# A fused gated cross-attention and mixture-of-experts kernel: attention scores from each head's own 32 rows, one maximum for two heads, and a regrouped order in each unit

## The edit

- Both kinds of score matmuls take only the head's own 32 rows of `qs` or `q2` and of `ks`, and matmuls that follow each other belong to different heads, rows and PSUM banks. `kz`, its clearing, its DMAs and their waits are gone; `ks` has four buffers instead of two.
- The two banks are one tensor `ps_s`; a pair of heads fills both, and one reduction reads both (128x1024 in place of two of 128x512).
- The order within a step is another one on TensorE, VectorE and ScalarE. The outputs of unit c - 1 are turned and normalized in step c and not in step c + 1; there is one step fewer. The values' projection and the turned outputs go to PSUM of `ps_qk` and no longer to the score banks.
- All weights are loaded during the attention, four parts at a time, in a loop without the kz DMAs between them.

```diff
--- before.py
+++ after.py
...
-        w_at = -(-nc.sbuf_base // 32) * 32
         w_sb = sb("w_sb", [P, E * EW])
-        kz = nc.alloc_sbuf_tensor_at("kz", [P, 4, 4, L], F32R, offset=w_at + (E - 1) * EW * 4)
...
-        ks = sb("ks", [P, 2, L], F32R)
+        ks = sb("ks", [P, 4, L], F32R)
...
-        bank = [stack.enter_context(nc.psum_tensor(f"bank{i}", [P, 512], F32)) for i in range(2)]
+        ps_s = stack.enter_context(nc.psum_tensor("ps_s", [P, 2, 512], F32))
+        bank = [ps_s[:, i, :] for i in range(2)]
         ps_st = stack.enter_context(nc.psum_tensor("ps_st", [P, 4, 512], F32))
         ps_qk = stack.enter_context(nc.psum_tensor("ps_qk", [P, 2, L], F32))
         ps_x = stack.enter_context(nc.psum_tensor("ps_x", [P, 2, L], F32))
         ps_m = ps_x[:, 1, :]
-        ps_v = bank[1][:, 0:L]
-        ps_t = bank[0][:, 0:L]
+        ps_v = ps_qk[:, 0, :]
+        ps_t = ps_qk[:, 1, :]
...
-        STEPS_TAIL = range(22, 36)
+        STEPS_TAIL = range(22, 35)
...
-            def spread_k(p, c):
-                slot = c % 4
-                if isinstance(p, int) and c == 0:
-                    sp.wait_ge(S["kz_zero"], 1)
-                reach(sp, "stacks_done", 4, p, c + 1)
-                for h in range(4):
-                    rows = slice(32 * h, 32 * h + 32)
-                    src = ks[rows, c % 2, :].bitcast(F32)
-                    sp.dma_start(kz[rows, slot, h, :].bitcast(F32), src).then_inc(kz_in[slot], 16)
...
-            def load_weights(p, c):
...
-                sp.dma_start(dst, src).then_inc(S["w_in"], 16)
-            parts = (E - 1) * W_PARTS
-            for c in range(4):
-                spread_k(0, c)
-                if c == 0:
-                    rest = cx_sb[:, L:].rearrange("p (t l) -> p t l", l=L)
-                    sp.dma_start(rest, cx_v[:, 1:, :]).then_inc(S["cx_in"], 16)
-                load_weights(0, c)
-            with sp.Fori(0, parts // 4 - 1) as p:
-                for c in range(4, 8):
-                    spread_k(p, c)
-                    load_weights(p, c)
-            for c in range(parts, NU):
-                spread_k(0, c)
-            sp.wait_ge(S["st_done"], 2 * NU)
-            sp.dma_start(w_sb[:, parts * WP:].rearrange("p (n f) -> p n f", f=WP),
-                         wts[parts:].rearrange("n p f -> p n f")).then_inc(S["w_in"], 16)
+            rest = cx_sb[:, L:].rearrange("p (t l) -> p t l", l=L)
+            sp.dma_start(rest, cx_v[:, 1:, :]).then_inc(S["cx_in"], 16)
+            for part in range(E * W_PARTS):
+                if part % 4 == 0:
+                    sp.wait_ge(S["stacks_done"], part // 2 + 2)
+                sp.dma_start(w_sb[:, part * WP:(part + 1) * WP], wts[part]).then_inc(S["w_in"], 16)
...

...
+            def exponents(p, c, pair):
+                reach(act, "st_done", 16, p, 2 * c + pair + 1)
+                if pair == 0:
+                    reach(act, "pv_done", 8, p, c - 1)
+                nc.scalar.activation(
+                    es[:, c % 2, 2 * pair:2 * pair + 2, :, :].rearrange("p h k q -> p (h k q)"),
+                    ps_st[:, 2 * pair:2 * pair + 2, :].rearrange("p h f -> p (h f)"),
+                    ACT.Exp, scale=float(D) ** -0.5).then_inc(S["exp_done"], 1)
...
+                if is_unit(c):
+                    exponents(p, c, 0)
...
+                move_values(p, c)
+                if is_unit(c):
+                    exponents(p, c, 1)
...
-            def maxima(p, v, h):
-                if h < 3:
-                    reach(dve, "s_done", 24, p, 3 * v + h + 1)
-                else:
-                    reach(dve, "s3_done", 8, p, v + 1)
-                V.tensor_reduce(mraw[:, v % 2, h, :], turn_bank(v, h)[:].rearrange("p (k f) -> p k f", k=2),
+            def maxima(p, v, pair):
+                reach(dve, "s_done", 16, p, 2 * v + pair + 1)
+                V.tensor_reduce(mraw[:, v % 2, 2 * pair:2 * pair + 2, :], ps_s[:].rearrange("p h (k f) -> p h k f", k=2),
                                 AX, ALU.max).then_inc(S["max_done"], 1)
...
+                if is_unit(c + 2):
+                    maxima(p, c + 2, 0)
+                x1 = x_sb[:, summed * L:(summed + 1) * L] if summed == NT - 1 else att[:]
+                if c % 4 == 2 and is_tile(summed):
+                    reach(dve, "att_done", 2, p, summed + 1)
+                    V.tensor_tensor(x1, x_tile(p, summed, x_sb), att[:], ALU.add).then_inc(S["x1_done"], 1)
+                if c == -2:
+                    deviations(2, 1, NT)
+                if c % 4 == 2 and is_tile((c + 6) // 4):
+                    layernorm_in(p, (c + 6) // 4)
+                if c % 4 == 2 and is_tile(summed):
+                    reach(dve, "x1_done", 2, p, summed + 1)
+                    V.bn_stats(st6[:, 0, :], x1).then_inc(S["x2_stat"], 1)
                 if c == NU + 2:
                     for t in range(NT - 3, NT - 1):
                         layernorm_out(t)
...
                 if is_unit(c + 4):
                     v = c + 4
...
                     reach(dve, "lo_done", 8, p, v + 1)
                     reach(dve, "mT_done", 8, p, v - 3)
                     reach(dve, "st_done", 16, p, 2 * v - 6)
...
                     V.scalar_tensor_tensor(out=qs[:, v % 4, :], in0=proj_psum(v)[:, 0, :], scalar=bq_sb[:, quad:quad + 1],
                                            in1=lo_q[:], op0=ALU.add, op1=ALU.subtract)
...
+                    V.scalar_tensor_tensor(out=ks[:, v % 4, :], in0=proj_psum(v)[:, 1, :], scalar=bk_sb[:, quad:quad + 1],
                                            in1=lo_k[:], op0=ALU.add,
                                            op1=ALU.subtract).then_inc(S["stacks_done"], 1)
+                if c % 4 == 2 and is_tile(summed):
+                    dve.wait_ge(S["root_done"], 1)
+                    reach(dve, "x2_stat", 2, p, summed + 1)
+                    reach(dve, "x1_kept", 2, p, summed + 1)
+                    V.bn_aggr(mv2[:, summed, :] if summed == NT - 1 else pair2[:], st6[:, 0, :]).then_inc(S["x2_aggr"], 1)
                 if is_unit(c + 2):
...
+                    maxima(p, c + 2, 1)
+                if c % 4 == 1 and is_tile(turned):
+                    reach(dve, "aT_done", 2, p, turned + 1)
+                    if turned == 0:
+                        dve.wait_ge(S["gates_done"], 1)
+                    reach(dve, "x1_kept", 2, p, turned + 1)
+                    V.tensor_scalar(att[:], ps_t, bv_sb, gt[:, 0:1],
+                                    ALU.add, ALU.mult).then_inc(S["att_done"], 1)
+                if is_unit(c - 1):
+                    reach(dve, "oT_done", 8, p, c)
+                    V.reciprocal(rec[:, (c - 1) % 2, :, :], o_v[:, :, :, D]).then_inc(S["rec_done"], 1)
                 if is_unit(c + 2):
                     v = c + 2
                     cols = mx[:, v % 2, :, :].rearrange("p k (h d) -> p k h d", h=4)
                     m_v = mraw[:, v % 2, :, :].rearrange("p h k -> p k h")
...
+                    reach(dve, "max_done", 16, p, 2 * v + 2)
                     reach(dve, "mT_done", 8, p, v - 1)
                     V.tensor_copy(cols[:, :, :, 3 * D], m_v).then_inc(S["mxh_done"], 1)
...
+                if is_unit(c - 1):
+                    v = c - 1
+                    reach(dve, "rec_done", 8, p, v + 1)
+                    half = on[:, (v // 4) % 2, :, (v % 4) * 32:(v % 4) * 32 + 32].rearrange("p k (h d) -> p k h d", d=D)
+                    V.tensor_tensor(half, o_v[:, :, :, 0:D],
+                                    rec[:, v % 2, :, :].unsqueeze(3).broadcast_to([P, 2, 4, D]),
+                                    ALU.mult).then_inc(S["norm_done"], 1)
                 if is_unit(c + 2):
...
+                    reach(dve, "mxh_done", 8, p, c + 3)
                     V.tensor_tensor(cols[:, :, :, 3 * D + 1], m_v, cols[:, :, :, 3 * D],
                                     ALU.subtract).then_inc(S["mx_done"], 1)
...
                 if c == -3:
                     prepare()
...
-            def scores(p, v, h):
-                reach(pe, "max_done", 32, p, 4 * v + (-1, 0, 2, 1)[h])
-                if h == 0:
-                    k_spread(pe, p, v)
+            def scores(p, v, pair):
+                reach(pe, "max_done", 16, p, 2 * v + pair)
+                reach(pe, "stacks_done", 8, p, v + 1)
                 for qc in range(2):
-                    ins = mm(turn_bank(v, h)[:, qc * L:(qc + 1) * L], lhsT=qs[:, v % 4, qc * P:(qc + 1) * P],
-                             rhs=kz[:, v % 4, h, :], start=True, stop=True)
-                ins.then_inc(S["s_done" if h < 3 else "s3_done"], 1)
+                    for i in range(2):
+                        rows = slice(64 * pair + 32 * i, 64 * pair + 32 * i + 32)
+                        ins = mm(ps_s[:, i, qc * L:(qc + 1) * L], lhsT=qs[rows, v % 4, qc * P:(qc + 1) * P],
+                                 rhs=ks[rows, v % 4, :], start=True, stop=True)
+                ins.then_inc(S["s_done"], 1)
```

(126 more changed lines are left out.)

29 lines of the change are left out of this document (removed).

## The computation

```python
def attention(x1, x2, Wq, bq, Wk, bk, Wv, bv):      # 16 batches, 64 channels, length 256
    q, k, v = proj(x1^T, Wq, bq), proj(x2^T, Wk, bk), proj(x2^T, Wv, bv)   # 8 heads of 8
    scores = einsum('bhqd,bhkd->bhqk', q, k) / sqrt(8)
    attn = softmax(scores, axis=-1)
    return swapaxes(einsum('bhqk,bhkd->bhqd', attn, v), 1, 2)

x = x + tanh(g_xattn) * attention(layernorm(x), ctx, ...)
xt = layernorm(x).reshape(1024, 256)
top_w, top_idx = top_k(xt @ gate_w.T, 2)            # 8 experts, 2 of them for each row
y = sum over e of combine[:, e] * ((silu(xt @ w1[e].T) * (xt @ w3[e].T)) @ w2[e].T)    # hidden size 704
x = x + tanh(g_ffn) * y
```

## Baseline

| | |
|---|---|
| median of 3 runs | 414.95 us (414.28 to 419.28) |
| span of the profiled execution, first to last instruction | 412.2 us |
| busy in the span: PE, PEld | 358.9 us (87%), 260.0 us (63%) |
| busy in the span: DVE, ACT, POOL | 267.2 us (65%), 164.0 us (40%), 51.5 us (12%) |
| mean granted TensorE clock | 0.952 |

### One profiled run, no edit

How to read it: one execution, slowest core, us unless ns; L and a number is a source line. 1 busy time by engine, 2 the same in 40 slices (tenths; PEclk the granted TensorE clock), 3 DMA queues, 4 the chain that set the end, 5 groups by cost and what they waited for, 6 DMA issues and landing times.

```text
span 412.2 us, 8048 instructions
## 1 busy us (share of the span) xinstructions
PE 358.9 (87%) x2423; PEld 260.0 (63%) x2424; DVE 267.2 (65%) x702; ACT 164.0 (40%) x333; POOL 51.5 (12%) x67
## 2 busy tenths in 40 slices
PE   3499999999999999987618999999999999999920
PEld 2276776767677777764604667676767777677620
DVE  4856788887878888775683455565555456555516
ACT  2335776767676777657301111221121122112110
POOL 5000000000000000000020022121111222111110
PEclk9998999999999999999657999999999999999985
DMA  5633444444444442004400000101010010100028
GB/s 181 207 114 123 134 133 138 129 135 135 132 133 134 131 135 78 26 11 166 155 13 14 13 27 32 34 27 34 30 26 25 25 38 25 35 28 25 25 67 269
DMA packets 19483, 34.47 MB, mean 84 GB/s; under 512 B 3616, under 2 KB 13856, under 8 KB 19456
## 3 DMA queue, kind: packets, MB, share of 16 engines
q1 hardware_dynamic: 17584, 29.01, 22.4%
q0 software_dynamic: 1872, 5.11, 4.1%
HBM read 25.33 MB, written 4.59 MB: 73 GB/s over the span
## 4 chain that ended last, share of the span: by engine, by line
PE 78%; DMA 8%; DVE 6%; issue 4%; SPq 2%; ACT 1%; POOL 0%; DVEq 0%; POOLq 0%; ACTq 0%
PE bank L1063 11%; PE ps_qk L1080 11%; PE bank L882 10%; PE ps_st L1063 8%; PE ps_x L898 8%; PE ps_st L891 7%; PE ps_qk L935 5%; DMA work_a<-xn_dram,gidx 5%; PE ps_qk L936 3%; PE ps_st L1072 3%; PE ps_x L1003 2%; PE ps_x L953 2%; PE ps_x L1041 2%; PE ps_x L1053 1%; PE ps_x L1005 1%
## 5 line engine op out<-in xcount | busy, mean ns | idle before, releaser
L614 DVE TENSOR_REDUCE mraw<-bank 128x2 f32<-128x512 f32 x128 | 84.5, 677 | 8.8 <-PE bank L882 8.0
L484 ACT ACTIVATE work_a<-ps_st 128x1024 f32<-128x1024 f32 x64 | 62.9, 1023 | 7.1 <-PE ps_st L891 4.3
L882 PE MATMUL bank<-kz,qs 128*128 128x256 f32 x256 | 57.9, 323 | 7.1 <-DMA kz<-ks 5.2
L1080 PE MATMUL ps_qk<-w_sb,work_a 128*128 (+1 forms) x228 | 57.0, 386 | 1.4 <-issue 0.8
L1063 PE MATMUL bank<-w_sb,work_a 128*128 x152 | 55.1, 487 | 2.6 <-DVE work_a L806 2.1
L882 PEld LDWEIGHTS bank<-kz,qs 128*128 128x128 f32 x256 | 39.4, 200 | 24.2 <-issue 10.2
L1063 PE MATMUL ps_st<-w_sb,work_a 128*128 x152 | 48.1, 458 | 0.0
L773 DVE TENSOR_TENSOR work_b<-cst,pos 128x2048 bf16<-128x2048 f32 x21 | 48.0, 2284 | 0.0
L1080 PEld LDWEIGHTS ps_qk<-w_sb,work_a 128*128 128x128 f32 (+1 forms) x228 | 40.4, 190 | 8.3 <-issue 3.8
L526 ACT ACTIVATE work_a<-bank 128x352 f32<-128x352 f32 x19 | 8.8, 464 | 91.2 <-PE bank L1063 91.2
L891 PE MATMUL ps_st<-q,kz 128*128 128x256 f32 x256 | 38.5, 294 | 0.0
(11 more groups left out here) (129 smaller groups left out, 449.1 us busy)
## 6 DMA issues: line engine op xcount, KB each, us to landing
w_sb<-in_wts SPq DMA_DIRECT2D x28, 544.0 KB, 3.7
kz<-ks SPq DMA_DIRECT2D x128, 32.0 KB, 1.8
w_sb<-in_wts SPq DMA_DIRECT2D x1, 2176.0 KB, 9.2
work_a<-y_dram SPq DMA_DIRECT2D x8, 256.0 KB, 4.7
xn_dram<-cx_sb SPq DMA_DIRECT2D x8, 128.0 KB, 4.0
out<-x_sb SPq DMA_DIRECT2D x8, 128.0 KB, 2.1
x_sb<-in_xin SPq DMA_DIRECT2D x1, 896.0 KB, 7.5
cx_sb<-in_ctx SPq DMA_DIRECT2D x1, 896.0 KB, 5.7
```

What stands on the lines that cost most here:

```text
L484: nc.scalar.activation(es[:, c % 2, 2 * pair:2 * pair + 2, :, :].rearrange("p h k q -> p (h k q)"), ps_st[:, 2 * pair:2 * pair + 2, :].rea ...
L614: V.tensor_reduce(mraw[:, v % 2, h, :], turn_bank(v, h)[:].rearrange("p (k f) -> p k f", k=2), AX, ALU.max).then_inc(S["max_done"], 1)
L882: ins = mm(turn_bank(v, h)[:, qc * L:(qc + 1) * L], lhsT=qs[:, v % 4, qc * P:(qc + 1) * P], rhs=kz[:, v % 4, h, :], start=True, stop=True)
L1080: ins = mm(ps_y, lhsT=hT[0:FB[k], j % 2, k, :], rhs=w_sb[0:FB[k], bass.ds(e * EW + UPW + ((j % 2) * 3 + k) * L, L)], start=(j % 2 == 0 and ...
```

## Timing with the edit

Change in run time: +11.9%.

The changed kernel takes 464.47 us (median of 4 runs, 461.01 to 468.85) against 416.44 us for the kernel before; the ratio is 1.119, 95% interval 1.1141 to 1.1238. It is slower by 48 us. The ratios and intervals in this document are taken over the undisturbed runs alone, so a ratio can differ a little from the quotient of the two medians beside it. The profiled execution is the longest of the four, 468.85 us, with a span of 467.0 us.

A forecast was written before the change was run, and what follows sets the result against it. The prediction took TensorE's order to set the attention stage's pace, 5.25 us a unit, with VectorE 0.9 us behind. It summed 415 - 22 (units) - 7 (start) - 1 (dropped step) = 385 us, range 374 to 401.

The forecast's parts named there:

- The k DMAs leave the chain at the start, 7 us: Start of the attention: with k read in place, DMA issues and a 5.05 us transfer go, giving about 7 us.
- Two reductions of 1024 take 2.4 us a unit: VectorE in attention: two reductions take 2.4 us in place of four with 2.7; its work falls to about 4.05 us.
- Neighbouring 32-row matmuls overlap and save 1.0 to 1.5 us a unit: TensorE in attention: score matmuls on different rows and banks overlap in pairs, saving 1.0 to 1.5 us of 5.25.
- The new unit takes 4.5 us, so 22 us go: Attention stage: three engines nearly level, a unit 0.75 us shorter at 4.5 us, over about 30 units 22 us.
- One length for all steps: Attention stage: one figure of 4.5 us a unit was used for about 30 units, with no separate step kinds.
- The dropped step gives 1 to 2 us, and the experts' stage keeps its work: Attention has one step fewer, worth 1 to 2 us (1 in the sum); the experts' stage was to stay unchanged.
- The strongest way to the other side: no overlap and waits by turns, 423 us: Attention: 32-row matmuls cost like 128, TensorE and VectorE wait by turns, 0.5 us more a unit; no separate chance.

## Afterwards

### Why the prediction was wrong

The forecast was 385 us, 374 to 401, faster with a chance of 0.92; measured were 464.47 us, 1.119 times the time before.

**The main cause is TensorE's clock.** The change makes both kinds of score matmuls read 32 rows where they had read 128, and then much of the attention stage runs at 1.2 GHz and not at 2.4. A 128-row matmul that the change leaves alone takes 0.58 us in 20 of 32 units, where it had taken 0.39 and never more than 0.42. With 32 rows for both kinds of score matmuls as the only edit, the kernel before took 528.69 us (one run) in place of 414.46, all units at the half clock and TensorE shown busy without a gap. With 128 rows put back into the new order, all units ran at full clock and the time fell from 464.47 to 435.61 us, though the padded copy of k and its 128 DMAs came back with them. These 29 us are what the 32 rows cost in the end, with all that they save taken off. And matmuls added to the changed kernel, equal in number and columns, gave 472.05 us over 128 rows and 538.97 us (one run) over 32.

The Trainium skill, in "TensorE: Matmul & The Clock Gate", Part 1, says that the array runs at 2.4 GHz or, by default, at 1.2, set by how busy TensorE has been. The two levels agree with this trace (granted clock 1.00 and 0.50). Read as the profile's busy time, that rule would have left the old order with 32 rows at 2.4 GHz, as it shows 40.00 busy of 40 us; it ran at 1.2, and the measurement decides.

**The second cause is the order**, 21 us at full clock (435.61 against 414.46 us, for the changed kernel with its score matmuls over 128 rows of the padded k). Of four steps one now turns a tile's outputs, one projects values, one sums up a tile and one is plain. The loss doesn't lie in the pairs of heads: plain steps take 5.0 us and took 4.9. The turned outputs and the values' projection now use the bank of the q and k projection, and that projection stood idle 14.7 us of 120 in front of it, where it had not waited at all, 8.0 of them for VectorE's `att`, the instruction that empties the turned outputs from the bank. With the turning put ahead of the second pair of scores the time fell from 435.61 to 430.45 us, and these steps from 6.7 to 6.0. The rest stays open: after that edit the turned steps still take 6.0 us, the value steps 6.3 and those with the sums 5.5 to 5.7, where the steps of the kernel before took 4.9 to 5.7, and some 3 us more pass behind the last unit than before.

The steps of the prediction one by one:

- *The k DMAs leave the chain at the start, 7 us.* They left it, and the first unit reaches the same matmul 6.8 us earlier (19.87 against 26.67 us). That the size fits is in part luck: with the 128 rows and the DMAs back in the new order the first unit still reached it at 22.29 us, 4.4 us earlier than before, so at this matmul only 2.4 us go with them and the rest with the order. By the second unit the changed kernel led by 3.6 us (26.94 against 30.52), and with the DMAs back there was no lead left (31.07).
- *Two reductions of 1024 take 2.4 us a unit.* Right: 1221 ns each.
- *Neighbouring 32-row matmuls overlap and save 1.0 to 1.5 us a unit.* The overlap is there, and over four heads: at full clock 8 transposed score matmuls take 0.53 us where they took 1.20, and 0.82 even at the half clock. "TensorEngine Tiling (Array Packing)", Theoretical Speedup, in the Trainium skill gives up to four times for a dimension of at most 32; here it is 1.20 / 0.53 = 2.3 times, from the first start to the last end. It needs no new neighbours: in the old order, at full clock, the same 8 took 0.52 us. But that alone didn't shorten a unit there (5.14 us, with 5.17 before), so time saved on TensorE was not time saved in the unit. And in the changed kernel the saving was lost in all other matmuls: 16 for the values take 1.94 us at the half clock and 1.07 at the full one.
- *The new unit takes 4.5 us, so 22 us go.* This step failed. The three plain steps that the changed kernel ran at full clock did last 4.4 us in the mean, but at the half clock it is 7.2, and 9.0 where outputs are turned or values projected; the mean of all is 6.97 us, against 5.17. The step took the full clock for granted: it costed the new matmuls at the clock that the old ones had run at.
- *One length for all steps.* This failed too, by less: in the new order at full clock (with 128 rows) the steps with turned outputs or values take 1.3 to 1.7 us more than plain ones, where before the extra was 0.6 to 0.8. It matters for the forecast: of the changed kernel's own steps at full clock a plain one took 4.4 us, one with sums 4.5, one with values 6.2 and one with turned outputs 6.4. That makes 5.4 us a unit, an estimate from so few steps, and no less than the 5.17 of before. So even with the clock held the 22 us were not to be had in this order.
- *The dropped step gives 1 to 2 us, and the experts' stage keeps its work.* The stage kept its time, 200 us from its first gather on. The end of the attention didn't get shorter: from the last unit to that gather it takes 31.5 us, where it had been 25.6, and 30.3 in the new order with 128 rows.
- *The strongest way to the other side: no overlap and waits by turns, 423 us.* The direction came true, the mechanism didn't: there was overlap, and at full clock the plain steps were no longer than before. Of the waits in the new order, those found are at the shared projection bank.

### What to carry to other kernels

Before turning full-array matmuls into small row tiles, look at what else TensorE does in that stage: if it then falls from 2.4 to 1.2 GHz, every other matmul pays, and here that cost far more than the overlap gave (in the old order 412 us with half of the score matmuls on 32 rows, 529 us with all). Ask also whether the time that an engine saves will shorten the step: with half of the score matmuls overlapped at full clock, in the old order, the unit stayed within 1% of its length. Read the clock from the duration of a matmul that nobody changed, not from busy share or the recorded clock alone. And a PSUM bank that moves to another user takes that user's waits along: cost the steps that share it apart from the plain ones.

### What the runs showed of the hardware

- Over 32 rows in all score matmuls TensorE was shown busy in 40.00 of 40 us and yet ran at the half clock: the unchanged matmul took 0.58 us in all 32 units. A busy share of 100% doesn't mean the full clock.
- The clock was shown as 1.00 in stretches where the unchanged matmul had its half-clock length: in the first seven units of the changed kernel, up to 65 us, and in the whole attention stage, 270 us, of the old order with 32 rows.
- With half of the score matmuls over 32 rows (8 of 16 a unit) the clock held and the kernel took 412.12 us; the loss doesn't grow evenly with the number of matmuls changed.
- Eight matmuls over 32 rows of four heads took 0.52 us at full clock in the old order and 0.53 in the new one, where over 128 rows they had taken 1.20.
- Matmuls over 32 rows can start ahead of matmuls that stand before them in the program and use other rows: in 28 of 30 steps of the changed kernel the second pair's four transposed score matmuls (rows 64 to 127) started before the first pair's scores (rows 0 to 63). Over 128 rows all 30 steps kept the program's order.
